# A graph network and expert kernel: two slots for high parts and selections, seven gathered row tiles

**Profiler page.** One profiled execution on the slowest core, in us unless ns is written; L12 is line 12 of the kernel. 1 busy time (PEld: TensorE's weight loads), 2 busy tenths in 40 slices (PEclk: granted clock), 3 DMA queues, 4 the chain that ended last, 5 costly groups with the idle time before them and its releaser, 6 DMA issues.

```text
span 2566.9 us, 40265 instructions
## 1 busy us (share of the span) xinstructions
PE 2510.6 (98%) x9906; PEld 1632.6 (64%) x9906; DVE 1900.5 (74%) x5059; ACT 1484.9 (58%) x3471; POOL 1044.4 (41%) x1293
## 2 busy tenths in 40 slices
PE   7999999999999999999999999999999999999999
PEld 3444445555488875555568885554547888888887
DVE  5555555555599976555589995557748999999997
ACT  2322245556288875565458885555525666666665
POOL 2222245555244435555333333555533333333332
PEclk9999999999999999999999999999999999999999
DMA  4444368888355548888735556998843334533331
GB/s 131 132 134 135 132 186 264 273 266 269 103 165 165 164 155 270 268 269 269 235 101 164 161 168 220 326 322 258 273 148 91 99 99 140 165 102 94 102 102 64
DMA packets 208171, 460.91 MB, mean 180 GB/s; under 512 B 34895, under 2 KB 35207, under 8 KB 208004
## 3 DMA queue, kind: packets, MB, share of 16 engines
q0 software_dynamic: 64928, 207.55, 28.1%
q1 hardware_dynamic: 73812, 125.17, 14.1%
q10 hardware_dynamic: 69264, 126.12, 13.4%
HBM read 245.32 MB, written 213.93 MB: 179 GB/s over the span
## 4 chain that ended last, share of the span: by engine, by line
PE 93%; DVE 3%; DMA 2%; ACT 1%; issue 1%; SPq 0%; ACTq 0%; POOL 0%; DVEq 0%; POOLq 0%
PE psY L678 11%; PE psY L796 9%; PE psM L796 9%; PE psH L796 8%; PE psY L692 6%; PE psY L700 6%; PE psY L709 6%; PE psT L658 5%; PE psS L808 4%; PE psS L809 4%; PE psY L883 3%; PE psH L917 3%; PE psH L930 3%; PE psH L921 3%; PE psY L895 3%; PE psY L886 3%
## 5 line engine op out<-in xcount | busy, mean ns | idle before, releaser
L564 POOL DMA_INDIRECT rows<-y_rows,lists x471 | 491.1, 1043 | 468.4 <-PE psS L809 348.0
L1332 DVE TENSOR_TENSOR lows<-rows,highs 128x512 fp32r<-128x512 f32 x471 | 326.0, 692 | 357.6 <-ACT highs L964 348.7
L964 ACT ACTIVATE outs<-psS 128x512 f32<-128x512 f32 x471 | 279.4, 593 | 275.2 <-PE psS L809 265.7
L964 ACT ACTIVATE highs<-rows 128x512 fp32r<-128x512 f32 x471 | 294.7, 626 | 150.7 <-ACT outs L964 105.4
L808 PE MATMUL psS<-highs,sel 128*128 128x512 f32 x471 | 347.0, 737 | 13.8 <-ACT outs L964 8.5
L571 POOL DMA_INDIRECT rows<-sum_rows,nodeI x158 | 211.1, 1336 | 313.0 <-DVE rows L1340 298.2
L678 PE MATMUL psY<-wy,res 128*128 128x512 f32 x632 | 285.9, 596 | 0.7 <-ACT res L964 0.7
L964 ACT ACTIVATE outs<-psY 128x512 f32<-128x512 f32 x237 | 141.7, 599 | 223.3 <-PE psY L678 213.7
L796 PE MATMUL psM<-wz,res 128*128 128x512 f32 x544 | 255.4, 592 | 0.0
L796 PE MATMUL psY<-wz,res 128*128 128x512 f32 x536 | 251.6, 592 | 0.0
L796 PE MATMUL psH<-wz,res 128*128 128x512 f32 x528 | 247.9, 592 | 0.0
(11 more groups left out here) (204 smaller groups left out, 4911.6 us busy)
## 6 DMA issues: line engine op xcount, KB each, us to landing
sum_rows<-outs ACTq DMA_DIRECT2D x471, 256.0 KB, 3.9
y_rows<-outs SPq DMA_DIRECT2D x237, 256.0 KB, 2.0
rows<-in_x POOLq DMA_DIRECT2D x78, 256.0 KB, 3.0
outs<-in_x SPq DMA_DIRECT2D x78, 256.0 KB, 2.6
out_rows<-res SPq DMA_DIRECT2D x78, 256.0 KB, 2.0
rows<-y_rows,lists POOLq DMA_INDIRECT x471, 4.4
z_rows<-res SPq DMA_DIRECT2D x13, 512.0 KB, 5.4
res<-z_rows SPq DMA_DIRECT2D x13, 512.0 KB, 3.9
```

Source lines behind the costliest of these rows:

```text
L564: pool.indirect_dma_start(out=rows[:, t % RING, :], out_offset=None, in_=y_d, in_offset=bass.IndirectOffsetOnAxis(ap=col(srcT, t), axis=0) ...
L964: act.activation(o, i_, ACT.Copy).then_inc(signal, 1)
L1332: dve.tensor_tensor(lows[:, t % RING, :], rows[:, t % RING, :], highs[:, g, :].bitcast(F32), ALU.subtract)\
```

**Starting point.**

| what | value |
|---|---|
| median of 3 runs | 2570.76 us (2570.03 to 2573.92) |
| profiled execution, its time | 2568.55 us |
| profiled execution, its span | 2566.9 us |
| TensorE matmuls busy | 2510.6 us (98%) |
| TensorE weight loads busy | 1632.6 us (64%) |
| VectorE busy | 1900.5 us (74%) |
| ScalarE busy | 1484.9 us (58%) |
| GpSimd busy | 1044.4 us (41%) |
| gather stage of the first layer, 335 to 655 us | TensorE busy 315.67 of 320.00 us, DMA share 0.81 |
| second layer, 980 to 1310 us | TensorE busy 326.81 of 330.00 us, DMA share 0.76 |
| third layer, 1625 to 1950 us | TensorE busy 313.39 of 325.00 us, DMA share 0.76 |

**Computes.**

```python
def _sage_layer(x, src, dst, Wl, bl, Wr, a):
    msg = x[src]
    agg = segment_sum(msg, dst, num_segments=n)
    deg = segment_sum(ones(src.shape[0]), dst, num_segments=n)
    agg = agg / maximum(deg, 1.0)[:, None]
    out = agg @ Wl + bl + x @ Wr
    return where(out >= 0, out, a * out)

x = x + gnn(_layernorm(x), edge_index, ...)      # three _sage_layer, 512 -> 512
x = x + moe(_layernorm(x)[None], ...)[0]         # 8 experts, 512 -> 64 -> 512, top 2
```

**Change tried.**

`highs` and `sel` have two slots in place of four, and the row ring has seven in place of eight (the buffer `rows` keeps its size). A slot is reused when the sum that last read it is done: `summed(eng, t, l)` waits for the sum of tile t of layer l, and `emptied(eng, slot, l)` for the last sum of a layer that used a row slot.

```diff
--- before.py
+++ after.py
@@ -32,7 +32,7 @@
 STEP = 2.0 ** 12
 UNDER = 1.0 - 2.0 ** -13
 FIRST, LATE = 3, 9
-RING = 8
+RING = 7
 AWAY = 26
 
 
@@ -86,7 +86,7 @@
         wz_at = nc.sbuf_base
         wz = sb("wz", [P, C, D])
         rows_at = nc.sbuf_base
-        rows = sb("rows", [P, RING, D])
+        rows = sb("rows", [P, 8, D])
         wy_at = rows_at + 16 * D
         outs_at = nc.sbuf_base
         outs = sb("outs", [P, 4, D])
@@ -127,7 +127,7 @@
         cwT = nc.alloc_sbuf_tensor_at("cwT", [P, 2, P], F32R, offset=lists_at)
 
 
-        highs = nc.alloc_sbuf_tensor_at("highs", [P, 4, D], F32R, offset=hw_at)
+        highs = nc.alloc_sbuf_tensor_at("highs", [P, 2, D], F32R, offset=hw_at)
         up_raw = nc.alloc_sbuf_tensor_at("up_raw", [P, C, D], F32, offset=res_at)
         up_high = nc.alloc_sbuf_tensor_at("up_high", [P, C, D], F32R, offset=res_at)
         up_low = nc.alloc_sbuf_tensor_at("up_low", [P, C, D], F32R, offset=res_at + 16 * D)
@@ -160,7 +160,7 @@
         x_low = nc.alloc_sbuf_tensor_at("x_low", [P, D], F32R, offset=bvec_at)
         x_cross = nc.alloc_sbuf_tensor_at("x_cross", [P, 2, D], F32R, offset=outs_at + 8 * D)
         lows = nc.alloc_sbuf_tensor_at("lows", [P, RING, D], F32R, offset=rows_at)
-        sel = nc.alloc_sbuf_tensor_at("sel", [P, 4, P], F32R, offset=hTs_at)
+        sel = nc.alloc_sbuf_tensor_at("sel", [P, 2, P], F32R, offset=hTs_at)
         lower, ones, first = (hTs[:, 0, k, :] for k in range(3))
         onehot = hTs1.bitcast(BF16).rearrange("p (g n) -> p g n", g=4)
         mendM = hTs1[:, 0:2 * ET].rearrange("p (b t) -> p b t", b=2)
@@ -358,6 +358,15 @@
         START_SLOT = (1, 0)
         MEND_SLOT = (2, 3)
 
+        def summed(eng, t, l):
+
+            g = t % 4
+            eng.wait_ge(seg_ps[g], l * uses(g) + t // 4 + 1)
+
+        def emptied(eng, slot, l):
+
+            summed(eng, ET - 1 - (ET - 1 - slot) % RING, l)
+
         def stored(eng, b, l):
 
             for g in range(4):
@@ -464,7 +473,7 @@
                 for b, r in BLOCKS:
                     stored(sp, b, l)
                     if b == 0:
-                        sp.wait_ge(seg_ps[START_SLOT[b]], (l + 1) * uses(START_SLOT[b]))
+                        emptied(sp, START_SLOT[b], l)
                     sp.dma_start(rows[0:r, START_SLOT[b], :], starts_d[b * P:b * P + r]).then_inc(mend_in[b], 16)
 
                 for g in range(4):
@@ -560,7 +569,7 @@
             def gather_edge(i, c, l):
                 t, g, n = at(i, c, 4)
                 if t >= RING:
-                    pool.wait_ge(seg_ps[g], l * uses(g) + n + 1 - RING // 4)
+                    summed(pool, t - RING, l)
                 pool.indirect_dma_start(out=rows[:, t % RING, :], out_offset=None, in_=y_d,
                                         in_offset=bass.IndirectOffsetOnAxis(ap=col(srcT, t), axis=0),
                                         bounds_check=NT * P - 1).then_inc(edge_in[t % RING], 16)
@@ -585,7 +594,7 @@
                 for b, r in BLOCKS:
                     stored(pool, b, l)
                     g = MEND_SLOT[b]
-                    pool.wait_ge(seg_ps[g], (l + 1) * uses(g))
+                    emptied(pool, g, l)
                     last = P * P - 1 if b == 0 else ZERO
                     pool.indirect_dma_start(out=rows[0:r, g, :], out_offset=None, in_=s_d[0:last + 1],
                                             in_offset=bass.IndirectOffsetOnAxis(ap=ixf[0:r, b:b + 1], axis=0),
@@ -805,8 +814,8 @@
                 pe.wait_ge(sel_set[g], used + 1)
                 pe.wait_ge(hi_set[g], used + 1)
                 pe.wait_ge(lo_set[g], used + 1)
-                pe.matmul(psS[g % 2][:, :], sel[:, g, :], highs[:, g, :], start=True, stop=False)
-                pe.matmul(psS[g % 2][:, :], sel[:, g, :], lows[:, t % RING, :], start=False, stop=True)\
+                pe.matmul(psS[g % 2][:, :], sel[:, g % 2, :], highs[:, g % 2, :], start=True, stop=False)
+                pe.matmul(psS[g % 2][:, :], sel[:, g % 2, :], lows[:, t % RING, :], start=False, stop=True)\
                   .then_inc(seg_ps[g], 1)
 
             pe.wait_ge(const_set, 10)
@@ -991,8 +1000,9 @@
                 t, g, n = at(i, c, 4)
 
                 act.wait_ge(edge_in[t % RING], landed(t, l))
-                act.wait_ge(seg_ps[g], l * uses(g) + n)
-                copy(highs[:, g, :], rows[:, t % RING, :], hi_set[g])
+                if t >= 2:
+                    summed(act, t - 2, l)
+                copy(highs[:, g % 2, :], rows[:, t % RING, :], hi_set[g])
 
             def take_sums(i, c, l):
                 t, g, n = at(i, c, 4)
@@ -1322,14 +1332,15 @@
 
             def select(i, c, l):
                 t, g, n = at(i, c, 4)
-                dve.wait_ge(seg_ps[g], l * uses(g) + n)
-                dve.tensor_scalar(sel[:, g, :], iota[:, :], col(headT, t), None, ALU.is_equal)\
+                if t >= 2:
+                    summed(dve, t - 2, l)
+                dve.tensor_scalar(sel[:, g % 2, :], iota[:, :], col(headT, t), None, ALU.is_equal)\
                    .then_inc(sel_set[g], 1)
 
             def low(i, c, l):
                 t, g, n = at(i, c, 4)
                 dve.wait_ge(hi_set[g], l * uses(g) + n + 1)
-                dve.tensor_tensor(lows[:, t % RING, :], rows[:, t % RING, :], highs[:, g, :].bitcast(F32), ALU.subtract)\
+                dve.tensor_tensor(lows[:, t % RING, :], rows[:, t % RING, :], highs[:, g % 2, :].bitcast(F32), ALU.subtract)\
                    .then_inc(lo_set[g], 1)
 
             def next_x(i, c, k):
```

**Outcome.** New time over old: 1.0119, so slower.

The changed kernel takes 2601.56 us in the median of four runs (2599.71 to 2603.33), the kernel before 2572.34 us beside it (2570.03 to 2576.22). The ratio is 1.0119, with a 95% interval of 1.0106 to 1.0131: slower by 29 us.

A forecast was written before the change was run, and what follows sets the result against it. TensorE was taken to bound the gather stages, with no work removed. A delay of 0.75 us in each of 33 product-free blocks gave 25 us over the kernel before, so 2596 us was predicted, range 2586 to 2604.

The forecast's parts named there:

- Which resource sets the pace, and where the loss would be: Gather stages: TensorE sets the pace, idle only 13.8 us before the sums; loss only at blocks without a product.
- The copy of the sums: Gather stages, between blocks with products: it moves back by 0.6 us and hides.
- The cause: Gather stages: copy to `highs`, subtraction and selection of tile t+2 wait for sum t, formerly t-2; copy plus subtraction 1.4 us.
- The count: Product-free blocks: 67 products over 79 blocks leave 12 a layer, 11 without the first, 33 in three layers.
- The price of one: One product-free block: matmul begins at about 454.02 instead of 453.27, 0.75 us later, after copy and subtraction.
- the sum of 25 us: All product-free blocks of three layers: 33 x 0.75 = 25 us added.
- The 1 us for VectorE's splitting in the third layer: Layer three: VectorE's extra splitting may add 1 us.
- The ring: Row slots, seven for eight: still leaves five sums, over 10 us, for a gather; nothing added.
- The way to the other side: Product-free blocks: late chain covered there too, or fewer such blocks, so time stays 2572 us; within 0.2% given 0.05.

**Why the prediction was right, and by how much it fell short.**

- **Which resource sets the pace, and where the loss would be: right.** TensorE was said to set the pace of the gather stages, and the loss to lie only in blocks of two edge tiles that have no node product. The idle time ahead of the sums went from 13.8 to 42.7 us while TensorE's busy time moved by 2.7 us; 39.1 of the 42.7 us stand at those places. The copy of the sums was said to move back and to hide: in such a block it ended 0.46 us before the matmul that then still waited for the subtraction. In ordinary blocks the sums stayed 2.18 us apart.
- **The cause: right, and shown.** Two slots make the copy to the high part of tile t+2 wait for sum t, so that copy, subtraction and matmul follow each other with nothing of TensorE's left to cover them. With two high-part slots alone (four selections) the kernel took 2599.99 us, with two selection slots alone 2582.21, with three slots of each 2569.02, beside 2570.95 for the kernel before. So the high parts' missing third slot is the main cause of the 29 us. The selections' alone costs 11 us and is hidden behind it.
- **The count: right.** 67 products over 79 blocks leave 12 blocks a layer without one; less the first block, that gave 33 places in three layers. In the trace before, 33 gaps of 0.22 or 0.23 us stand there, and in the changed kernel there are 33 gaps, 31 of them of 1.20 or 1.21 us and two in the third layer of 0.73 and 1.07.
- **The price of one: mis-sized.** I put 0.75 us more on each; it is 0.99 (1.21 less 0.22). The terms, from the sum's recorded end to the next matmul: 0.10 us until the copy to the high part starts, where I took the 0.04 that the copy of the sums had in the kernel before; 0.63 for the copy, as taken; 0.03 to the subtraction; 0.76 for the subtraction, where I took the 0.69 of before; 0.15 until the matmul starts, where I took 0.04 from a step between other engines. Together 1.67 in place of 1.44. Over all 33 the gaps total 39.1 us where they were 7.3, 32 us more; the sum of 25 us was short by 7.
- **The 1 us for VectorE's splitting in the third layer: not seen.** It might have added; but the gaps elsewhere, at the starts of the stages and in the third layer, fell from 6.5 to 3.6 us in all. Two other kernels with two high-part slots had 5.0 (eight row tiles) and 3.9 (four selections), each in one profiled execution, so a part of it is scatter, and why they fell stays open.
- **That the total came out close was in part luck.** 32 less 3 is 29 where I had 25: the price that was too low and the gaps that fell partly cancel. The measured 2601.6 us is 5.6 above the predicted 2596, inside the range of 2586 to 2604; 1.6 of these are the kernel before, which took 2572.3 us beside it and 2570.8 in the table that I started from.
- **The ring: right.** A seventh slot in place of eight was said to cost nothing. With eight tiles put back, the changed kernel took 2603.91 us, so no time came back; and with seven tiles but three slots of each the kernel took the time of the kernel before.
- **The way to the other side** was a late chain that is covered in the product-free blocks too. It is covered with three slots of each (2569.02 us), and not with two: 31 of the 33 gaps were 1.20 or 1.21 us.

The Trainium skill, "Perfetto Trace Analysis", section "Per-engine timelines", has ScalarE and VectorE run their queues strictly first in, first out. The trace agrees: in a block without a product of the changed kernel the copy of the sums, which had its input at 457.31 us, started at 457.94, behind the copy to `highs` (457.41) that stands ahead of it, and with two selection slots alone the waiting selection delayed a subtraction whose high part was ready.

**What to carry to other kernels.**

Count slots by how far ahead the preparing engines run, not by two: if the preparation of tile t+2 stands in program order ahead of the draining of tile t, it needs three slots, since with two it cannot begin before sum t ends. Here two cost 29 us of 2572 and three cost nothing. An average hides what that costs; look in the schedule for the places where the work that covers the chain is missing, price one of them, and count them. When a wait is put on two inputs of one consumer, the longer branch pays and hides the shorter, so buffers should be given back to the longer first. What is left is then the price of the shorter: here 11 us, with four high parts and two selections.

**What the runs showed that I had not expected.**

**Subtractions were 10% longer where a gather began just behind their start.** The 512-wide subtraction (two float32 inputs in on-chip memory) took 0.69 us in 450 of 471 cases before, and 0.76 us in 317 of 471 in the changed kernel. Sorted by when GpSimd's next gather instruction starts: of 328 with a gather that began within 0.07 us behind the subtraction's start, 322 took 0.74 to 0.77 us; the 143 others all took 0.68 or 0.69. Two subtractions of the changed kernel, one of each kind (start us, us, engine, line, operation; L573 is the gather, L1343 the subtraction):

```profile
458.07 0.76 DVE L1343 TENSOR_TENSOR lows<-rows,highs 128x512 fp32r<-128x512 f32 x1 [0.43 <-ACT highs L973]
458.11 1.01 POOL L573 DMA_INDIRECT rows<-y_rows,lists  x1 [1.18 <-PE psS L818]
...
459.42 1.01 POOL L573 DMA_INDIRECT rows<-y_rows,lists  x1 [0.30 <-issue]
...
459.64 0.69 DVE L1343 TENSOR_TENSOR lows<-rows,highs 128x512 fp32r<-128x512 f32 x1
```

At 458.07 the gather begins 0.04 us behind the subtraction. At 459.64 a gather is already under way, and the subtraction takes 0.69. ScalarE is not what tells them apart: in 119 of the 143 others it had an instruction under way as well. The change only moved the two into step. With two high-part slots alone they stayed so (318 of 325 such subtractions took 0.74 us or more, the other 146 took 0.68 or 0.69), and with two selection slots alone they fell apart again (median 0.685 us). That is a correlation over several kernels; no kernel was made to test it. The Trainium skill, "SBUF — State Buffer", section "SBUF: two separate sides", says that VectorE and GpSimd share a pair of ports which one holds for a whole instruction while the other blocks, and counts VectorE operations with two inputs in that memory among those concerned when the GpSimd operation reads it. This trace shows 0.07 us more and not a full block: both instructions overlap, and the gather lasts 1.01 us in either case. Whether the shared ports are behind the 0.07 us, no run here shows.

**The steps between engines were longer than those that I took.** From the subtraction's end to the matmul it was 0.15 us, where I had taken 0.04, the step to the copy of the sums; behind that copy the matmul followed at 0.05. The trace of the kernel before had the right row: in the six gaps that VectorE's subtraction ended, the matmul started 0.14 or 0.15 us behind it. From the sum's recorded end to ScalarE's copy to `highs` it was 0.10 us, where the copy of the sums, between the same two engines, had followed at 0.04; why, no run here shows. So a step is best read from a row with the same two engines and the same instructions.
